# Step sizes of a state-space scan: one VectorE operation, or a ScalarE relu and four GpSimd additions

## The diff under test

For chunks 1 to 3, ScalarE takes the maximum of `v` and 0 in place between the absolute value and the exponential of the softplus, and GpSimd adds the logarithm in four pieces of 128x512 at slots 41 to 44 of its turn. The last piece raises the semaphore that the store waits for. VectorE keeps the operation for chunk 0 only.

```diff
@@ GpSimd
+                def step_sizes(k, s):
+                    pool.wait_ge(s_soft, k * 3 + 3)
+                    i = pool.tensor_tensor(v[:, s, :], v[:, s, :], cv[:, s, :], ALU.add)
+                    if s == EK - 1:
+                        i.then_inc(s_dt, 1)
+
@@ GpSimd, turn(c)
+                        if pre and 41 <= u < 41 + EK:
+                            step_sizes(c + 1, u - 41)
                         if pre and u in (46, 48, 50, 52):
                             step_times_u((c + 1) * EK + (u - 46) // 2)
@@ ScalarE, softplus(k, n)
                     if n == 1:
                         act.wait_ge(s_soft, k * 3 + 1)
+                        if k:
+                            act.activation(v[:], v[:], ACT.Relu)
                         act.activation(cv[:], cv[:], ACT.Exp, scale=-1.0).then_inc(s_soft, 1)
@@ VectorE, turn(c)
-                        if pre and u == 42:
-                            step_sizes(c + 1)
```

## The program it belongs to

```python
x_ssm = jnp.einsum('bld,ed->ble', xc, x_proj_w)
dt = jax.nn.softplus(x_ssm[..., -1:] * dt_w[:, 0] + dt_b)   # 512 channels x 2048 tokens
...
def step(h, inp):
    dt_t, B_t, C_t, u_t = inp
    dA = jnp.exp(dt_t[..., None] * A)
    h = dA * h + (dt_t * u_t)[..., None] * B_t[:, None, :]
    y_t = jnp.sum(h * C_t[:, None, :], axis=-1) + D_param * u_t
    return (h, y_t)
```

## Where the time went without the edit

| | |
|---|---|
| median of 3 runs | 1626.46 us (1623.89 to 1626.49) |
| profiled execution, its own time | 1628.18 us |
| profiled execution, span of the trace | 1626.4 us |
| busy: TensorE matmul / VectorE / ScalarE / GpSimd | 82% / 64% / 51% / 38% |
| VectorE step sizes (L561) | 4 operations, first at 72.1, last at 467.9 us |
| scans (L551) | 256 operations, 325.0 us busy, mean 1270 ns |

### One profiled run, no edit

The page is one execution under the profiler, slowest core; times in us unless marked ns, Lnnn a source line. Parts: engine busy times, 40 slices in busy tenths (PEclk is TensorE's granted clock), DMA queues, the critical chain, the costliest instruction groups (busy, mean ns, idle before and its releaser), DMA issues. The chain is left out here.

```text
span 1626.4 us, 19955 instructions
## 1 busy us (share of the span) xinstructions
PE 1331.3 (82%) x7105; PEld 785.5 (48%) x7148; DVE 1041.1 (64%) x1582; ACT 823.2 (51%) x1149; POOL 611.0 (38%) x479
## 2 busy tenths in 40 slices
PE   4265686888687788785888998888899999999996
PEld 1021232344234334454534345332368888888886
DVE  2387996899599999227383643725577555455546
ACT  3567757855774563214574774866542222222221
POOL 3188788578767766111000000001123232232233
PEclk8577787999798899897999999999999999999998
DMA  5043442333243332000000000000041322222111
GB/s 174 32 156 110 159 148 91 126 130 127 79 143 118 125 130 89 0 21 1 1 1 3 1 1 2 1 2 30 3 139 40 112 86 92 84 93 62 60 61 56
DMA packets 67457, 117.42 MB, mean 72 GB/s; under 512 B 7713, under 2 KB 17185, under 8 KB 67361
## 3 DMA queue, kind: packets, MB, share of 16 engines
q1 hardware_dynamic: 67360, 116.19, 21.5%
HBM read 109.61 MB, written 6.55 MB: 71 GB/s over the span
## 5 line engine op out<-in xcount | busy, mean ns | idle before, releaser
L1292 ACT ACTIVATE probs<-banks 128x1024 f32<-128x1024 f32 (+3 forms) x320 | 268.7, 894 | 140.8 <-PE banks L1563 76.2
L551 DVE TENSOR_TENSOR_SCAN h<-decay,h_last,banks 128x512 f32<-128x512 f32 x256 | 325.0, 1270 | 1.4 <-ACT decay L312 0.9
L223 POOL TENSOR_TENSOR h<-h,c_rep 128x1024 f32<-128x1024 f32 x128 | 302.2, 2361 | 51.8 <-DVE h L551 43.8
L709 PE MATMUL banks<-du,pick 128*128 128x512 f32 x256 | 153.7, 625 | 109.1 <-DVE h L551 84.8
L1725 POOL TENSOR_TENSOR e_h_lo<-e_hid,e_h_hi 128x512 fp32r<-128x512 f32 x96 | 124.2, 1294 | 296.8 <-ACT e_h_hi L1752 296.8
L312 ACT ACTIVATE decay<-decay,a_rep 128x512 f32<-128x512 f32 x256 | 177.2, 716 | 101.9 <-DMA decay<-step_sizes 100.9
L1745 ACT ACTIVATE e_silu<-banks 128x512 f32<-128x512 f32 x96 | 57.3, 597 | 294.5 <-PE banks L1898 294.5
L541 DVE TENSOR_TENSOR banks<-banks,b_rep 128x512 f32<-128x512 f32 x256 | 173.7, 679 | 44.9 <-PE banks L709 44.0
L1787 DVE TENSOR_TENSOR e_gu<-e_silu,banks 128x512 f32<-128x512 f32 x96 | 66.0, 687 | 172.0 <-PE banks L1898 168.7
L1560 PE MATMUL banks<-qT,kT 128*128 128x512 bf16 (+3 forms) x597 | 157.5, 359 | 22.4 <-ACT probs L1292 15.1
L709 PEld LDWEIGHTS banks<-du,pick 128*128 128x128 f32 x256 | 53.7, 212 | 210.5 <-DVE h L551 156.5
(11 more groups left out here) (259 smaller groups left out, 2651.1 us busy)
## 6 DMA issues: line engine op xcount, KB each, us to landing
decay<-step_sizes SPq DMA_DIRECT2D x256, 256.0 KB
e_c_ring<-routing_weights SPq DMA_DIRECT2D x64, 192.0 KB, 2.9
e_c_ring<-routing_weights SPq DMA_DIRECT2D x64, 128.0 KB, 2.9
step_sizes<-v SPq DMA_DIRECT2D x4, 1024.0 KB, 5.0
e_c_ring<-routing_weights SPq DMA_DIRECT2D x64, 64.0 KB, 2.5
gu_raw<-in_gu_wT_dram SPq DMA_DIRECT2D x4, 768.0 KB, 4.8
e_gu_raw<-in_gu_wT_dram SPq DMA_DIRECT2D x4, 768.0 KB, 4.9
x_tok<-in_x_dram SPq DMA_DIRECT2D x4, 512.0 KB, 7.8
```

Of the source, the lines that this page charges most:

```text
L223: pool.tensor_tensor(h[:, Q % HELD, j:j + 2, :], h[:, Q % HELD, j:j + 2, :], c_rep[:, c % 2:c % 2 + 1, :].broadcast_to([P, 2, CHUNK]), ALU ...
L551: dve.tensor_tensor_scan(h[:, Q % HELD, j, :], decay[:, K % DECAYS, :], banks[:, U + K % 4, :], h_last[:, column(K)], ALU.mult, ALU.add).t ...
L709: pe.matmul(banks[:, U + K % 4, :], pick[:, j % 2, i, :], du[:, s, j // 2, :], start=True, stop=True).then_inc(s_uf, 1)
L1292: act.activation(probs[:, u % RING, 2 * hp:2 * hp + 2, off:], banks[:, 2 * (w % 2):2 * (w % 2) + 2, off:], ACT.Exp).then_inc(s_exp, 1)
```

## Forecast, written ahead of the run

VectorE sets the pace during the scans, but in turns 1 and 2 ScalarE's gate and TensorE's product end last; +3.8 us (relu) and +0.5 us (turn 0, late store) give about +4.3 us, 1630.5 us, range 1623.5 to 1635.5.

## Measured

Slower: a run takes 0.70% more time than it did.

| | before | after |
|---|---|---|
| median | 1626.46 us (5 runs, 1623.89 to 1627.65) | 1638.99 us (5 runs, 1632.4 to 1639.67) |
| ratio | | 1.0070, 95% interval 1.0056 to 1.0085 |
| profiled execution's own time / span | 1628.18 / 1626.4 us | 1638.99 / 1637.2 us |
| VectorE busy | 1041.1 us | 1032.3 us |
| ScalarE busy | 823.2 us | 828.2 us |

What follows compares the result with a forecast made beforehand.

Steps and rivals of the forecast that it cites:

- VectorE's gain is hidden in turns 1 and 2: Around slot 41's gate, VectorE already idles 0.55 us for TensorE's product, so the 3.16 us taken from it only lengthen a wait.
- The relu pushes that gate by 1.91 us in each of these turns: On ScalarE ahead of slot 41's gate, the relu makes gate, product and VectorE 1.91 us later; twice that is +3.8 us.
- Turn 0 loses its gain to the late decays: No gate there: VectorE first gains 3.16 us, but pieces ending 5.5 us later cancel it; table switches may cost 1 us.
- in turns 1 and 2 the late store has some 5 us of slack, but may delay the next gates a little: Store of step sizes behind GpSimd's pieces: mostly absorbed in turns 1 and 2; together with turn 0 put at +0.5 us.

## Review

### Why the prediction had the direction right and the size wrong

The prediction was +4.3 us, 1630.5 us with a range up to 1635.5; the kernel took 1638.99 us, +12.5 us. The main cause of the loss is the late store of the step sizes: GpSimd ends its fourth piece behind a gating pair (its multiplication of two scanned groups by C), so the store starts 5.3 to 5.8 us later against its turn, the row loads queue behind it, ScalarE waits for the rows in the decays of slots 46 to 49, and the MLP gate that ScalarE makes at slot 49 comes too late for TensorE, for which VectorE then waits. TensorE moreover makes the product behind that gate at a lower clock. With the store alone made 4.5 us late in the kernel before, it took 1633.05 us, a ratio of 1.0047 (1.0033 to 1.0061), against 1.0070 for the change. Below, the lag is how much later the same scan starts than in the trace of the kernel before.

- **VectorE's gain is hidden in turns 1 and 2: right.** The MLP gate of slot 41 ends last there, as the trace of before already said by TensorE's wait of 2.82 us for it. After the change VectorE idles 6.08 us ahead of the product instead of 0.55 us.
- **The relu pushes that gate by 1.91 us in each of these turns: right in kind, roughly in size.** In the trace after, the lag across the gate grows by 2.5 us in turn 1 (1.3 to 3.8) and 1.9 in turn 2 (6.9 to 8.8). With the relu alone added to the kernel before it took 1629.19 us, a ratio of 1.0023 (1.0010 to 1.0036). The parts do not add up: with the relu put into the activation that writes `v`, so that no operation is added for it (a negative `v` then counts as 0 in all of the softplus), the change still took 1636.93 us, a ratio of 1.0069 (1.0053 to 1.0086), no different from the change's 1.0070 (1.0056 to 1.0085). The relu's share of the change is therefore known only as somewhere from nothing to a few us. The Trainium skill, page "ScalarE: Activation LUTs", section "Table sets: the hidden batching unit", states that relu is in every table set; the trace agrees for the one set in use here, as no table load stands before the relu and the exponential after it follows at once (468.00 + 1.91 us, next at 469.80).
- **Turn 0 loses its gain to the late decays: right.** The gain of about 3 us is there at slot 43. The decay that had come at 185.24 us came at 190.84 (190.9 was forecast), its scan waited 1.95 us and another, after two table switches, 1.19 us. The net is +1.3 us (0.2 to 1.5).
- **The step that failed: "in turns 1 and 2 the late store has some 5 us of slack, but may delay the next gates a little", put with turn 0 at +0.5 us.** The gates were named, but not sized, and the clock had no term. What the 5 us were measured to, the prediction does not say: the rows' own scans had more, at least 7.7 us from the end of a late decay to its scan in these turns of the trace before. The gate had less. ScalarE works in order, and behind the four late decays it has a table load, the z gate and the MLP gates of slot 49. Before the change the first of these ended at 485.79 us (485.20 + 0.59) in turn 2 and TensorE used it at 489.28: 3.5 us of slack, and 2.8 us in turn 1 (334.40 to 337.16). The store came 5.8 us late; the relu's push of the other engines gave some 2 us of that back, and what was left over made TensorE wait 0.48 us in turn 1 and 1.48 us in turn 2. Then the product behind the gate ran at a granted clock of 0.57 and 0.50, 3.38 and 3.78 us against 1.88 at 1.00 before, and the next such product started 4.76 and 6.00 us after it instead of 3.03 and 3.04: 1.7 and 3.0 us more. Measured, this step cost 3.2 us in turn 1 (lag 3.8 to 7.0) and 3.6 us in turn 2 (8.8 to 12.4), 6.8 us in all, and by these rows more of it is the clock than the wait.

Two runs show that the loss takes this path. With the same late rows, but the gates of slot 49 made two slots earlier, ahead of three of the four late decays, the second step fell to 0.5 and -0.2 us and the kernel took 1630.13 us (ratio 1.0034, 1.0018 to 1.0050). With the four pieces all ahead of the gating pair, so that the store was only 2.7 us late, TensorE did not wait and the step vanished in the trace (of an execution of 1626.15 us); the kernel took 1629.39 us in the median (ratio 1.0031, 1.0018 to 1.0045). GpSimd's extra time is not the cause: four additions whose result nobody reads, in the same places of the kernel before, changed nothing (1625.18 us, ratio 0.9997, 0.9988 to 1.0007).

What stays open: no run changes the clock alone. With the store alone made late, the product ran at 1.00 in both turns of the trace after waits of 1.68 and 1.43 us, so the late gate costs time without the lower clock too, and how often the clock falls is not known. The lag at the last scans is 13.6 us, but the spans differ by 10.8 us (1637.2 less 1626.4). The stages after the scans gave 2.8 us back in this pair of traces; nothing was run to say why.

### What to carry to other kernels

When a change makes data later, look for the slack of everything that stands behind the waiting instruction in its engine's queue, not only of the data's own consumer; here the rows' own scans had at least 7.7 us in turns 1 and 2, and an unrelated gate behind them only 2.8 and 3.5. Price a new wait of TensorE with its clock as well: waits of 0.48 and 1.48 us came with 1.7 and 3.0 us of slower work in the change, though waits of 1.68 and 1.43 us came with none where the store alone was late. Moving work from a busy engine to an idle one also moves the moment at which its result is signalled: one operation that signals at its end became four between which other work stands, and 2.5 of the 5.8 us came from that alone. Taking work from the engine that sets the pace of a stage brings nothing where it waits next for another engine.

### What the runs showed of the hardware

- The product after the gate of slot 49 ran at either of two clocks after much the same wait. In turn 2 of the change TensorE had waited 1.25 us for VectorE, made one product of 0.50 us, waited 1.48 us for ScalarE, and its granted clock was then 0.50 (1.2 of 2.4 GHz; four matmuls in 3.78 us). With the late store alone the waits were 1.25 and 1.43 us, and the clock was 1.00 (1.98 us). So a wait of this length can cost about 1.9 us more on the product, or nothing. In the five kernels in which TensorE did not wait for this gate, the product took 1.88 us at 1.00 in both turns of the trace. The Trainium skill, page "TensorE: Matmul & The Clock Gate", Part 1, states that the clock is at half after idleness. The trace of the change agrees, with 0.50 after these waits; the other trace shows that waits as long need not bring it. It may be why one kernel's times spread by several us (1632.4 to 1639.67 us for the change, 1625.16 to 1634.9 with the pieces ahead of the pair, 1623.1 to 1633.94 over all runs of the kernel before), but no run isolates that.
- VectorE's step size operation took 3.13 to 3.16 us in turns 0 to 2 before and 2.36 to 2.43 us with the relu alone added, where it started later; the same shape took 2.29 us for chunk 0. The rows show what differs: before, it started 0.99 to 1.02 us ahead of the end of GpSimd's multiplication by C, with the relu alone 0.21 to 0.29 us ahead of it, and for chunk 0 GpSimd was idle. Each time the excess over 2.29 us is this overlap less about 0.15 us, as if VectorE stood still beside GpSimd; no run was made to test that.
